# Expert rows added straight into the output, which holds x1, in a graph attention and mixture-of-experts layer

## What was changed

x1_dram is gone: `attend` writes x1 into `out`, `route` reads it from `out`, and the scatter-adds of `experts` go to `out`. Since out has no rows behind its 8192, the scatters get a bound (row numbers above N - 1 are skipped without an error), and all blank slots now hold the row number N. The closing copy is gone.

```diff
@@ project, GpSimd
-            nc.gpsimd.iota(blank[:, :, D].bitcast(U32), pattern=[[P, TILES]], base=N,
-                           channel_multiplier=1).then_inc(s_blank, 1)
+            nc.gpsimd.iota(blank[:, :, D].bitcast(U32), pattern=[[0, TILES]], base=N,
+                           channel_multiplier=0).then_inc(s_blank, 1)
@@ experts, SyncE
             for k in range(2):
                 sp.wait_ge(s_add[k], 16 * TILES * ((NS + 1 - k) // 2))
-            part = N // COPIES
-            for i in range(COPIES):
-                sp.dma_start(out[i * part:(i + 1) * part, :], acc[i * part:(i + 1) * part, :]).then_inc(s_out, 16)
-            sp.wait_ge(s_out, 16 * COPIES)
@@ experts, GpSimd
                 for j in range(TILES):
                     nc.gpsimd.indirect_dma_start(
-                        out=acc, out_offset=bass.IndirectOffsetOnAxis(rows[t % RING][:, j, D:D + 1].bitcast(U32), 0),
-                        in_=y[k][:, j, :], in_offset=None, compute_op=ALU.add).then_inc(s_add[k], 16)
+                        out=out, out_offset=bass.IndirectOffsetOnAxis(rows[t % RING][:, j, D:D + 1].bitcast(U32), 0),
+                        in_=y[k][:, j, :], in_offset=None, bounds_check=N - 1, oob_is_err=False,
+                        compute_op=ALU.add).then_inc(s_add[k], 16)
@@ layer
-    x1_dram = nc.dram_tensor("x1_scratch", [N + 2 * CH, D], F32, kind="Internal").ap()
-        attend(nc, x, adj, adj8, casts, filled, s_dram, x1_dram, slots, V, keep, ahead, H, O)
-    route(nc, x1_dram, slots, table, gamma, beta, wr, br, N)
-    experts(nc, slots, table, x1_dram, gamma, beta, w1, b1, w2, b2, out)
+        attend(nc, x, adj, adj8, casts, filled, s_dram, out, slots, V, keep, ahead, H, O)
+    route(nc, out, slots, table, gamma, beta, wr, br, N)
+    experts(nc, slots, table, gamma, beta, w1, b1, w2, b2, out)
```

More of the change, by code:

```diff
@@ L1141, in _, with experts @@
                              start=True, stop=True).then_inc(s_pos, 1)
-def experts(nc, slots, table, acc, gamma, beta, w1, b1, w2, b2, out):
+def experts(nc, slots, table, gamma, beta, w1, b1, w2, b2, out):
     N, DO = out.shape
@@ L1153, in experts @@
     AHEAD = 2
-    COPIES = 8
     with ExitStack() as ctx:
@@ L1210, in experts @@
         s_add = [sem("e_y_added0"), sem("e_y_added1")]
-        s_out = sem("e_out_stored")
         s_carry = sem("e_wait_carrier")
```

## The computation

```
x: 8192 x 256 f32, adj: 8192 x 8192 int32
x1 = x + graph_attention(layernorm(x), adj)          # 4 heads of 64, masked softmax over 8192
xn = layernorm(layernorm(x1), gamma, beta)
logits = xn @ Wr + br;  top 2 of 8 experts, w = softmax(top 2)
for e in range(8):
    h = gelu(xn @ W1[e] + b1[e])                     # 256 -> 512
    y += (h @ W2[e] + b2[e]) * w_full[..., e]        # 512 -> 256
out = x1 + y
```

## The kernel as it stood

| | us |
|---|---|
| median of 3 runs | 3060.5 (3059.08 to 3065.94) |
| the profiled execution's own time | 3063.11 |
| span of its profile | 3061.4 |
| TensorE busy | 2699.5 (88%) |
| VectorE busy | 2478.0 (81%) |
| ScalarE busy | 2392.1 (78%) |
| GpSimd busy | 565.6 (18%) |
| the 156 scatter-adds of line 1264 on GpSimd | 300.7 busy, 1928 ns mean |
| mean granted TensorE clock | 0.939 of full speed |

### One profiled run, no edit

The page is one execution under the profiler, slowest core; times in us unless marked ns, Lnnn a source line. Parts: engine busy times, 40 slices in busy tenths (PEclk is TensorE's granted clock), DMA queues, the critical chain, the costliest instruction groups (busy, mean ns, idle before and its releaser), DMA issues. The chain is left out here.

```text
span 3061.4 us, 101376 instructions
## 1 busy us (share of the span) xinstructions
PE 2699.5 (88%) x45118; PEld 2626.6 (86%) x45118; DVE 2478.0 (81%) x3069; ACT 2392.1 (78%) x3858; POOL 565.6 (18%) x453
## 2 busy tenths in 40 slices
PE   7869999999999999999999999999965008999994
PEld 7759999999999999999999999999964007999984
DVE  5598989999999999999999999899863006777773
ACT  4379999999999999999999999999821005666662
POOL 0000000000000000000000000000001763666663
PEclk9989999999999999999999999999955558999997
DMA  6738676666766667667676676752130227888886
GB/s 145 101 56 153 100 106 88 90 94 87 107 90 86 90 97 97 92 84 94 95 99 89 90 97 90 94 71 41 26 111 29 102 97 173 185 179 182 187 182 168
DMA packets 417383, 324.82 MB, mean 106 GB/s; under 512 B 303436, under 2 KB 377300, under 8 KB 407892
## 3 DMA queue, kind: packets, MB, share of 16 engines
q0 software_dynamic: 43200, 112.88, 31.2%
q1 hardware_dynamic: 373748, 205.46, 30.5%
HBM read 406.08 MB, written 150.37 MB: 182 GB/s over the span
## 5 line engine op out<-in xcount | busy, mean ns | idle before, releaser
L661 ACT ACTIVATE g_step<-src,dsharp 128x512 fp8e4<-128x512 f32 x3072 | 1897.2, 715 | 29.1 <-PE g_acc L820 28.4
L820 PE MATMUL g_acc<-V,g_B 128*128 128x130 f16 (+1 forms) x20480 | 1032.4, 210 | 42.1 <-DVE g_B L725 28.0
L820 PE MATMUL g_acc<-V,g_step 128*128 128x130 f16 (+1 forms) x20480 | 1033.3, 210 | 15.4 <-issue 15.3
L820 PEld LDWEIGHTS g_acc<-V,g_B 128*128 128x128 fp8e4 x20480 | 1005.8, 98 | 47.3 <-issue 45.9
L820 PEld LDWEIGHTS g_acc<-V,g_step 128*128 128x128 fp8e4 x20480 | 1004.9, 98 | 18.9 <-issue 18.6
L725 DVE TENSOR_TENSOR g_B<-g_step,g_A 128x2048 uint32<-128x2048 uint32 x256 | 584.4, 2283 | 10.5 <-issue 5.1
L731 DVE TENSOR_TENSOR g_step<-g_B,g_A 128x2048 uint32<-128x2048 uint32 x256 | 584.5, 2283 | 1.1
L704 DVE TENSOR_SCALAR g_step<-src,ndst 128x512 fp8e4<-128x512 f32 x1024 | 427.4, 479 | 68.9 <-PE g_acc L820 67.9
L59 POOL DMA_DIRECT2D adj_scratch<-in_adj x128 | 116.7, 912 | 1791.5 <-DVE g_B L725 1688.1
L1264 POOL DMA_INDIRECT x_scratch<-e_y,e_rows x156 | 300.7, 1928 | 203.3 <-ACT e_y L1300 148.0
L715 DVE TENSOR_SCALAR g_A<-raw 128x2048 fp8e4<-128x2048 fp8e5 x224 | 272.8, 1218 | 0.0
(11 more groups left out here) (167 smaller groups left out, 2238.0 us busy)
## 6 DMA issues: line engine op xcount, KB each, us to landing
adj_scratch<-in_adj POOLq DMA_DIRECT2D x128, 512.0 KB, 8.8
e_rows<-slot_scratch SPq DMA_DIRECT2D x39, 516.0 KB, 5.4
e_w1raw<-in_L_ffn_W SPq DMA_DIRECT2D x39, 512.0 KB, 5.7
e_w2raw<-in_L_ffn_W SPq DMA_DIRECT2D x39, 512.0 KB, 4.6
slot_scratch<-slot_scratch SPq DMA_DIRECT2D x38, 516.0 KB, 9.4
src<-src_scratch SPq DMA_DIRECT2D x16, 1024.0 KB, 11.5
p_xin<-in_x SPq DMA_DIRECT2D x16, 512.0 KB, 6.1
x_scratch<-g_sums POOLq DMA_DIRECT2D x16, 512.0 KB, 11.6
```

The lines of the kernel that those rows point to most:

```text
L661: last = nc.scalar.activation(step[Q % SETS][:, h, jj, :], src[c % 2][:, h, :], ACT.Sigmoid, bias=dsharp[:, QT * q + jj, h:h + 1], scale=S ...
L820: last = nc.tensor.matmul(acc[:, bank, at:at + hi - lo], mask[:, h, jj, t * P:(t + 1) * P], rows[:, lo:hi], start=(q == 0 and jj == 0 and ...
```

## A guess before measuring

TensorE was taken to pace the expert stage until 3010 us, with the last scatters and the closing copy behind it. 3060.5 - 28.3 (copy) - 0.5 (blank rows) = 3031.7, about 3032 us, range 3026 to 3041.

## On the chip

The kernel now needs 0.53% less time.

The kernel after takes 3044.68 us in the median of 7 runs (3041.68 to 3050.36), the kernel before in the same comparison 3060.68 us: a ratio of 0.9947, 95% interval 0.9931 to 0.9963. It is faster, by about 16 us, where 3032 us was forecast.

The account below looks back on a forecast made before the run.

Parts of the forecast that it names:

- The closing copy lies on the path: Program's end: the eight transfers from x1_scratch into out wait for all scatters, so all 28.3 us lie on the path.
- These 28.3 us hold only the copy: From SyncE's first copy at 3033.13 us to the span's end at 3061.4 us: only the copy, all removed.
- Half a microsecond for the skipped blank rows: Scatter landings in the tail: 3584 blank slots send no rows any more, which may shorten a landing; counted as 0.5 us.
- A small increase "would stay inside the free time": Expert-stage scatters: 0.1 us more each for the bound adds only the eight scatters behind TensorE, about a microsecond.
- GpSimd's own slack of some 0.6 us a step: Between steps' scatters on GpSimd: 3.49 us gap less 2.87 us landing wait leaves about 0.6 us free of 12.3 us.
- The rival that was named: Bounded scatters 0.5 us longer: GpSimd paces 39 steps, 1.4 us more each, 55 us in all, 3087 us; one in twenty or so.

## Afterwards

### Why the prediction was wrong

The forecast was 3032 us, 3026 to 3041; 3044.68 us was measured. The direction was right and the size too large: 28.8 us were to be gained and 16 us were.

**The closing copy lies on the path: right.** No compute engine worked behind the last scatter, and with the copy alone taken out of the kernel before it took 3037.41 us, 22.6 us less.

**"These 28.3 us hold only the copy": a term too large by about 4 us.** The span from SyncE's first copy to the end of the program was put down to the copy whole. The last scatter's start lies 31.99 us ahead of the end with the copy and 7.56 us without it, so the copy is worth 24.4 us; 3.8 us of the 28.3 us are an end of the program that stays without the copy. The trace before could have told it: from 3058 us to the end at 3061.4 us its DMA engines show a busy share of 0.00, where it is 1.00 from 3033 to 3058 us.

**Half a microsecond for the skipped blank rows: about 1 us in the traces, too small to matter.** The landing that the last step waits for went from 3.69 to 2.73 us; with the register writes beside it, 0.6 us of this was left up to the last scatter. From the last scatter to the end it is 7.05 us, against 7.56 us with neither copy nor skipping. Writing x1 into out instead of a scratch tensor changed no step: with the bound's register written only once, the steps took 12.29 us as in the kernel before.

**A small increase "would stay inside the free time": the step that failed, and the main cause of the miss.** The price of the bound was looked for in the duration of GpSimd's scatters and in GpSimd's own slack of some 0.6 us a step. The scatters became no longer (1884 ns in the mean against 1928 ns). But each bound, written as a constant, became a register write ahead of its scatter, and the one behind the step's wait moved the first scatter by 0.5 us, to 0.58 us ahead of VectorE's cast of xTh, the rounded input of TensorE's next product. There the cast took 0.97 us instead of 0.69 us in 31 of the 36 steps whose casts start between 2560 and 3010 us. TensorE's next product starts 0.10 us behind the end of the subtraction that follows the cast, before as after, so it had next to no slack: in the kernel after TensorE waits ahead of such a product 31 times, in the kernel before twice. So a later start on an engine that nobody seemed to wait for lengthened TensorE's steps from 12.29 to 12.56 us wherever it hit the cast. Over the 37 steps of the trace that is 7.4 us: some 0.27 us in 31 of them, less 0.9 us that five long casts had cost the kernel before already.

The 0.6 us were no measure of the free time either. They came from one landing behind TensorE's end (2.87 us). In ten of the 38 steps of the kernel before the first scatter starts 3.55 us or more behind the last one of the step before, up to 4.32 us. This lengthened a step only in the five cases where it put the scatter 0.52 to 0.80 us ahead of the cast: from one cast to the next it is then 12.35 to 12.64 us, by just as much more than 12.29 us as the cast is longer.

What shows this: with the bound in a register that is written once, all else as in the kernel after, the kernel took 3033.22 us (3030.14 to 3040.47, against 3041.68 to 3050.36), the cast 0.69 us, the steps 12.29 us. With a constant bound that skips nothing put into the kernel before, copy and scratch kept, it took 3071.14 us against 3063.64 us, ratio 1.0026 [1.0016, 1.0036], the cast 0.94 us. And with the first scatter of the kernel after held back until the cast was done, later in its step than in any other version, it took 3031.64 us with steps of 12.29 us, so the lateness itself costs nothing. The rival that was named, scatters longer by 0.5 us each that let GpSimd pace the steps (3087 us), didn't occur.

Single steps say the same of the collision. In the kernel after the five steps with a short cast last 12.29 to 12.30 us from cast to cast, the others 12.55 to 12.57 us. In the kernel before one cast starts 0.52 us behind a scatter that came late, and is long as well:

```profile
2915.57 1.63 POOL L1264 DMA_INDIRECT x_scratch<-e_y,e_rows  x1 [4.06 <-ACT e_y L1300]
2916.09 1.04 DVE L1346 CAST e_xTh<-e_xT 128x1024 fp32r<-128x1024 f32 x1 [0.91 <-ACT e_xT L1292]
```

In the kernel after one cast starts 0.25 us ahead of a scatter that had to wait for a landing, and is short:

```profile
2968.39 0.69 DVE L1341 CAST e_xTh<-e_xT 128x1024 fp32r<-128x1024 f32 x1 [0.91 <-ACT e_xT L1287]
2968.64 1.87 POOL L1258 DMA_INDIRECT out<-e_y,e_rows  x1 [4.83 <-DMA out<-e_y,e_rows]
```

By the Trainium skill, page "SBUF — State Buffer", section "Who interferes with whom", VectorE's casts in a two-port mode and GpSimd share one pair of ports as a lock, and whichever starts first makes the other wait. The trace agrees in part: with the scatter first by 0.58 us the cast grows to 0.97 us, and with the cast first it stays at 0.69 us. But in the usual step of the kernel before, where the scatter is first by 1.09 us, the cast stays at 0.69 us too and it is the scatter that is long, 1.87 us where the shortest take 1.55 us. Nor is every scatter of 1.87 us held up by this cast: where the first scatter is held back and starts 0.83 us behind the cast's end, it takes 1.86 us.

Put together from the runs: 24.4 us for the copy, 7.4 us back through the steps, about 1 us less at the tail, makes 3060.7 - 24.4 + 7.4 - 1 = 3042.7 us; 3044.68 us is the median. The 2 us that are left are less than the kernel after differs by from run to run (3041.68 to 3050.36 us); what sets them stays open.

### What to carry to other kernels

An engine that nobody waits for can still lengthen the critical path, by when it works. Before adding anything ahead of a GpSimd DMA, even a register write, look in the timeline at what VectorE does in the microsecond behind it and whether TensorE waits for that. Write a scatter's bound into a register once, outside the loop; here that took the kernel after from 3044.68 to 3033.22 us. When a closing stage is removed, expect to gain up to its last packet and not up to the end of the span: 24.4 us here, and not 28.3 us.

### What the runs showed of the hardware that was not expected

- A register write in GpSimd's queue between a wait and an indirect DMA takes 0.5 us: the first scatter of a step starts 4.00 us instead of 3.49 us behind the last one. Ahead of the other three it costs nothing: they follow each other after 0.30 us with and without it.
- A scatter disturbs a cast only in part of the scatter's own time. In the kernel before, the five casts that start 0.52, 0.61, 0.73, 0.78 and 0.80 us behind a first scatter take 1.04, 0.94, 0.81, 0.77 and 0.74 us: each ends 1.54 to 1.56 us behind the scatter's start, which is about what a short scatter takes (1.55 us). Casts that start 0.93 us or more behind it, or 0.39 us or less, take 0.69 us. In the kernel after the edge is near 0.5 us: one cast that starts 0.51 us behind its scatter still takes 0.69 us. A cast that starts 0.30 us behind is shown in the lines below, from the kernel before. A lock held for the whole of a GpSimd instruction, as the Trainium skill's page "SBUF — State Buffer" has it in "Who interferes with whom", doesn't fit this case; here the measurement decides. Which part of the scatter's work is in the way stays open.

```profile
2965.31 1.55 POOL L1264 DMA_INDIRECT x_scratch<-e_y,e_rows  x1 [4.28 <-DMA x_scratch<-e_y,e_rows]
2965.61 0.69 DVE L1346 CAST e_xTh<-e_xT 128x1024 fp32r<-128x1024 f32 x1 [0.91 <-ACT e_xT L1292]
```

- Skipped rows save bytes and not packets. The queue of GpSimd's DMAs moved 43200 packets in both kernels, with 112.88 MB before and 109.24 MB after, about 1 KB less for each of the 3584 blank slots. At the end, from 3023 to 3027 us, the DMA engines move 1 GB/s in the kernel after, so that the rows of the 38th step are as good as all skipped, and yet that step's last scatter still takes 2.73 us from its start to its landing.

```profile
q0 software_dynamic: 43200, 112.88, 31.2%
```

```profile
q0 software_dynamic: 43200, 109.24, 30.6%
```

- The end of the program takes about 3.8 us behind the last landing: without the copy 7.56 us from the last scatter's start, less the 3.72 us after which SyncE saw it landed in the kernel before.
